# A keys matmul in 64-row halves, and probabilities written from ScalarE's queue

## What was changed

In the first self attention the scores of both token halves of a chunk go to one PSUM tile of two banks. Each token half takes two matmuls, one with features 0 to 63 and their 256 keys, one with features 64 to 127 and theirs, in different banks. They are issued on every second tick, copied by one ScalarE instruction of 1024 columns, and kept in two SBUF buffers of two ticks each instead of three of one. In `mixed` all value matmuls of a chunk come first and then all residual ones, which use only the 64 rows of `qT` and `wr` that hold the filled part, alternating between the lower and the upper 64 rows; in chunks 2 and 3 the columns of the output are arranged differently and the copy to `v` is two instructions. In the second self attention the eight writes of a tick's probabilities are issued by ScalarE as the last thing in tick n, and no longer by SyncE as the first thing in tick n + 1. Left out below are the places in `tops` and `replace` where `sS[:, n % 3, ...]` becomes `sS[:, n // 2 % 2, n % 2, ...]` and the wait `s_sS` counts pairs.

```diff
@@ -353,7 +353,8 @@
         qs, ve, r, nw = (sc.sb(n, [P, NT, TOTAL]) for n in ("q_sum", "q_var", "q_rstd", "q_newton"))
         mx, d8 = sc.sb("top8", [P, 2, 8, 8]), sc.sb("top8_shifted", [P, 2, 8, 8])
         s8, r8, nb = (sc.sb(n, [P, 2, 8]) for n in ("sum8", "one_by_sum8", "minus_top"))
-        rep, e, em, sS = (sc.sb(n, [P, k, 8 * NK]) for n, k in (("chosen", 2), ("probs", 2), ("kept", 3), ("scores", 3)))
+        rep, e, em = (sc.sb(n, [P, k, 8 * NK]) for n, k in (("chosen", 2), ("probs", 2), ("kept", 3)))
+        sS = sc.sb("scores", [P, 2, NT, 8 * NK])
         wT = sc.sb("wT", [P, PR, S])
         hk, hq = sc.sb("hk", [P, H // 2, S]), sc.sb("hq", [P, H // 2, S])
         ex, at = sc.sb("ex", [P, 4 * S]), sc.sb("at", [P, 2, 8, P])
@@ -362,7 +363,7 @@
         stats, mv = sc.sb("stats", [P, 2, NT, 6]), sc.sb("mean_var", [P, 2, NT, 2])
         lve, rstd, mr = (sc.sb(n, [P, 2, NT]) for n in ("ln_ve", "ln_rstd", "ln_mean_rstd"))
         power = sc.sb("ln_power", [P, NT])
-        score = [sc.ps(f"score{i}") for i in range(2)]
+        score = sc.ps("score", (P, 2, 512))
         turn, single = sc.ps("turned"), sc.ps("single")
         double = [sc.ps(f"double{i}", (P, 1024)) for i in range(2)]
         (s_set, s_xT, s_xTs, s_q, s_qb, s_sq, s_qs, s_ve, s_lnq, s_r0, s_nw, s_r, s_qn, s_qTp, s_qT, s_sc, s_sS, s_mx, s_rep, s_d8, s_e8, s_s8, s_r8, s_nb, s_e, s_un, s_em,
@@ -534,12 +535,18 @@
         def tensor(pe):
             pe.wait_ge(s_set, 2)
 
-            def scores(n):
-                b, c, t = n // NS, n % NS // 2, n % 2
+            def scores(m):
+
+                b, c = m // QC, m % QC
                 pe.wait_ge(s_qT, 3 * b + c // 2 + 1)
-                if n >= 2:
-                    pe.wait_ge(s_sS, n - 1)
-                nc.tensor.matmul(score[n % 2][:, :], qT[:, b % 2, c, t * P:(t + 1) * P], kblk[:, c % 4, :], start=True, stop=True).then_inc(s_sc, 1)
+                if m >= 1:
+                    pe.wait_ge(s_sS, m)
+                for t in range(NT):
+                    for i in range(2):
+                        r = slice(64 * i, 64 * i + 64)
+                        ins = nc.tensor.matmul(score[:, i, S * t:S * t + S], qT[r, b % 2, c, t * P:(t + 1) * P], kblk[r, c % 4, S * i:S * i + S],
+                                               start=True, stop=True)
+                ins.then_inc(s_sc, 1)
 
             def turn_kept(n):
                 pe.wait_ge(s_em, n + 1)
@@ -554,16 +561,21 @@
                 o = double[seat[use][0]]
                 pe.wait_ge(s_wT, NS * b + 2 * c + 2)
                 free(pe, use)
-                for a in range(4):
+                cells = [(t, a) for t in range(NT) for a in (0, 2, 1, 3)] if c in (2, 3) else [(0, a) for a in (0, 2, 1, 3)]
+                for t, a in cells:
+                    tok = slice(t * P, (t + 1) * P)
                     if c in (2, 3):
-                        for t in range(NT):
-                            to, tok = slice(512 * t + a * P, 512 * t + (a + 1) * P), slice(t * P, (t + 1) * P)
-                            nc.tensor.matmul(o[:, to], wT[:, 4 * c + a, tok], vblk[:, 4 * c + a, :], start=True, stop=False)
-                            ins = nc.tensor.matmul(o[:, to], qT[:, b % 2, c, tok], wr[:, a, :], start=False, stop=True)
+                        to = slice(512 * (a // 2) + S * t + P * (a % 2), 512 * (a // 2) + S * t + P * (a % 2) + P)
+                        nc.tensor.matmul(o[:, to], wT[:, 4 * c + a, tok], vblk[:, 4 * c + a, :], start=(t == 0 and a % 2 == 0), stop=False)
                     else:
-                        to = slice(a * S, (a + 1) * S)
-                        nc.tensor.matmul(o[:, to], vblk[:, (4 * c + a) % 16, :], wT[:, 4 * c + a, :], start=True, stop=False)
-                        ins = nc.tensor.matmul(o[:, to], wr[:, a, :], qT[:, b % 2, c, :], start=False, stop=True)
+                        nc.tensor.matmul(o[:, a * S:(a + 1) * S], vblk[:, (4 * c + a) % 16, :], wT[:, 4 * c + a, :], start=(a % 2 == 0), stop=False)
+                for t, a in cells:
+                    r, tok = slice(64 * (a // 2), 64 * (a // 2) + 64), slice(t * P, (t + 1) * P)
+                    if c in (2, 3):
+                        to = slice(512 * (a // 2) + S * t + P * (a % 2), 512 * (a // 2) + S * t + P * (a % 2) + P)
+                        ins = nc.tensor.matmul(o[:, to], qT[r, b % 2, c, tok], wr[r, a, :], start=False, stop=(t == 1 and a % 2 == 1))
+                    else:
+                        ins = nc.tensor.matmul(o[:, a * S:(a + 1) * S], wr[r, a, :], qT[r, b % 2, c, :], start=False, stop=(a % 2 == 1))
                 ins.then_inc(s_C, 1)
 
             def pairs(use):
@@ -641,26 +653,27 @@
                     if use[0] == "C":
                         mixed(use)
                 if 0 <= T + 2 < NS * NB:
-                    scores(T + 2)
+                    if T % 2 == 0:
+                        scores((T + 2) // 2)
                 for use in order.get((T, "single"), ()):
                     alone(use)
 
         def scalar(act):
             nc.scalar.preload_act_table_set("natural_log_exp_and_others")
 
-            def copy_scores(n):
-                act.wait_ge(s_sc, n + 1)
-                if n >= 3:
-                    act.wait_ge(s_rep, n - 2)
-                    act.wait_ge(s_e, n - 2)
-                nc.scalar.copy(sS[:, n % 3, :], score[n % 2][:, :]).then_inc(s_sS, 1)
+            def copy_scores(m):
+                act.wait_ge(s_sc, m + 1)
+                if m >= 2:
+                    act.wait_ge(s_rep, 2 * m - 2)
+                    act.wait_ge(s_e, 2 * m - 2)
+                nc.scalar.copy(sS[:, m % 2, :, :].rearrange("p t (i k) -> p i t k", i=2), score[:, :, :].rearrange("p i (t k) -> p i t k", t=NT)).then_inc(s_sS, 1)
 
             def probs(n):
                 act.wait_ge(s_nb, n + 1)
                 if n >= 2:
                     act.wait_ge(s_un, n - 1)
                 for k in range(8):
-                    ins = nc.scalar.activation(e[:, n % 2, k * NK:(k + 1) * NK], sS[:, n % 3, k * NK:(k + 1) * NK], ACT.Exp,
+                    ins = nc.scalar.activation(e[:, n % 2, k * NK:(k + 1) * NK], sS[:, n // 2 % 2, n % 2, k * NK:(k + 1) * NK], ACT.Exp,
                                                bias=nb[:, n % 2, k:k + 1], scale=1.0 / TINY)
                 ins.then_inc(s_e, 1)
 
@@ -691,7 +704,10 @@
                     if i in (2, 3):
                         if b >= 1:
                             act.wait_ge(s_AV, 4 * (b - 1) + 2 * (i - 2) + 2)
-                        nc.scalar.copy(v[:, :, 8 * (i - 2):8 * (i - 2) + 8, 0:DH], o[:, :].rearrange("p (t h e) -> p t h e", t=NT, e=DH)).then_inc(s_v, 1)
+                        for k in range(2):
+                            ins = nc.scalar.copy(v[:, :, 8 * (i - 2) + 4 * k:8 * (i - 2) + 4 * k + 4, 0:DH],
+                                                 o[:, 512 * k:512 * k + 512].rearrange("p (t h e) -> p t h e", t=NT, e=DH))
+                        ins.then_inc(s_v, 1)
                     else:
                         if hh(b, i) > 1:
                             act.wait_ge(s_hh, hh(b, i) - 1)
@@ -733,7 +749,8 @@
                 if (b := block_at(T, -12)) is not None:
                     rstd_q(b)
                 if 0 <= T + 1 < NS * NB:
-                    copy_scores(T + 1)
+                    if T % 2 == 1:
+                        copy_scores((T + 1) // 2)
                 if 0 <= T - 1 < NS * NB:
                     top_probs(T - 1)
                     probs(T - 1)
...
@@ -1925,13 +1942,6 @@
                                  skewed((eq, ek)[side][(k // 2) % 2], g, h0, 8)).then_inc((s_bq, s_bk)[side][k % 2], 16)
 
             for n in ticks:
-                if quad(n - 1):
-                    m = n - 1
-                    sp.wait_ge(s_exp, 4 * m + 4)
-                    for g in range(NG):
-                        lo, hi, _ = window(g)
-                        p0 = GR * (g % 4)
-                        sp.dma_start(skewed(es, g, 4 * (m % 4), 4), E[p0:p0 + GR, 4 * (m % 2):4 * (m % 2) + 4, g // 4, lo:hi]).then_inc(s_es[m % 2], 16)
                 if quad(n - 2):
                     m = n - 2
                     sp.wait_ge(s_es[m % 2], 16 * NG * (m // 2 + 1))
@@ -2194,6 +2204,12 @@
                     nc.scalar.copy(xT[:, s % 2, :, :], misc[:, :].rearrange("p (c k) -> p c k", c=DC)).then_inc(s_xTs, 1)
                 if quad(n + 4):
                     copy_rows(n + 4)
+                if quad(n):
+                    act.wait_ge(s_exp, 4 * n + 4)
+                    for g in range(NG):
+                        lo, hi, _ = window(g)
+                        p0 = GR * (g % 4)
+                        act.dma_start(skewed(es, g, 4 * (n % 4), 4), E[p0:p0 + GR, 4 * (n % 2):4 * (n % 2) + 4, g // 4, lo:hi]).then_inc(s_es[n % 2], 16)
 
         def vector(dve):
 
```

More of the change, by code:

```diff
@@ L749, in tops @@
             def tops(n):
-                dve.wait_ge(s_sS, n + 1)
+                dve.wait_ge(s_sS, n // 2 + 1)
```

(4 more changed lines are left out.)

## The computation

```python
# first self attention: 48 slots a token (16 heads, k, v and q), 16 features a slot
q = _ln((x @ Wq.T + bq).reshape(-1, 48, 16), gq, bq_ln)
scores = einsum('bnd,nkd->bnk', q, normalized_keys)          # 64 keys a slot
sc = softmax(scores where among the top 8, else -1e6)
out = einsum('bnk,nkd->bnd', sc, value) + q @ Wres.T + bres  # 32 features a slot
out = (out @ Wmem.T + bmem)                                  # 64 features a slot
hk, hv, hq = elu(k part) + 1, v part, elu(q part) + 1
lo = causal linear attention of hq, hk, hv, over its denominator
y = _ln(h + lo @ Wo.T, g_out, b_out)

# second self attention: 16 heads of 16 features
attn = softmax(q k^T + rows of q by relative position + rows of k by relative position)
out = attn v
S = attn summed over each of 63 relative positions           # 61 of them single diagonals
out = (out + S @ rpe_v_table) @ w_proj.T + b_proj
```

## Baseline

| | |
|---|---|
| time, median of 3 | 5614.97 us |
| profiled execution, its own time | 5616.89 us |
| its span | 5615.1 us |
| TensorE matmul busy, share of span | 4734.6 us, 84% |
| TensorE weight load busy | 3573.6 us, 64% |
| VectorE busy | 2942.3 us, 52% |
| ScalarE busy | 2929.2 us, 52% |
| GpSimd busy | 1851.3 us, 33% |
| mean granted TensorE clock | 0.922 |

### One profiled run, no edit

How to read it: one execution, slowest core, us unless ns; L and a number is a source line. 1 busy time by engine, 2 the same in 40 slices (tenths; PEclk the granted TensorE clock), 3 DMA queues, 4 the chain that set the end, 5 groups by cost and what they waited for, 6 DMA issues and landing times. The chain is left out here.

```text
span 5615.1 us, 113002 instructions
## 1 busy us (share of the span) xinstructions
PE 4734.6 (84%) x38113; PEld 3573.6 (64%) x38113; DVE 2942.3 (52%) x12817; ACT 2929.2 (52%) x6767; POOL 1851.3 (33%) x2230
## 2 busy tenths in 40 slices
PE   5899999996896899996599999958888885888794
PEld 3677777775554677774477777746666652555563
DVE  3666666673563344442344444437777772455224
ACT  1867677673564333331255555527777771445333
POOL 1666666664111244444111222101222221111443
PEclk6999999997898899998699999979999996999897
DMA  1000000000112111111388888833333322000224
GB/s 28 1 9 9 9 9 7 7 5 8 42 35 53 32 34 35 34 35 31 93 194 194 192 191 196 191 84 97 96 93 95 99 67 86 24 29 30 61 62 136
DMA packets 648520, 383.53 MB, mean 68 GB/s; under 512 B 276195, under 2 KB 633995, under 8 KB 647696
## 3 DMA queue, kind: packets, MB, share of 16 engines
q1 hardware_dynamic: 639088, 359.47, 24.9%
q0 software_dynamic: 8864, 16.83, 1.0%
HBM read 236.79 MB, written 141.19 MB: 67 GB/s over the span
## 5 line engine op out<-in xcount | busy, mean ns | idle before, releaser
L2564 ACT ACTIVATE xa_E<-xa_E,xa_neg_max 128x256 f32<-128x256 f32 x1024 | 436.9, 501 | 21.4 <-DVE xa_neg_max L2637 21.0
L2633 DVE CUSTOM_DVE_ANT_0 xa_E<-xa_scores,xa_mask 128x256 f32<-128x256 f32 x1024 | 371.9, 420 | 66.2 <-PE xa_scores L2498 64.4
L663 ACT ACTIVATE sa_probs<-sa_scores,sa_minus_top 128x64 f32<-128x64 f32 x1536 | 386.1, 342 | 0.2
L2145 ACT ACTIVATE sa_E<-sa_E,sa_top 128x256 f32<-128x256 f32 x512 | 218.3, 497 | 273.6 <-DVE sa_top L2215 273.6
L2484 PE MATMUL xa_turned<-xa_ident,xa_E 128*128 128x128 f32 x2048 | 286.1, 278 | 37.7 <-ACT xa_E L2564 26.8
L461 POOL TENSOR_TENSOR sa_kept<-sa_probs,sa_chosen 128x512 f32<-128x512 f32 x192 | 244.0, 1271 | 216.3 <-ACT sa_probs L663 206.5
L1477 POOL TENSOR_TENSOR ff_act<-ff_act,ff_masks 128x512 f32<-128x512 f32 x128 | 162.2, 1267 | 455.3 <-DVE ff_act L1645 455.3
L1638 DVE TENSOR_TENSOR ff_gate_up_second<-ff_gate_up_first,ff_change 128x512 f32<-128x512 f32 x128 | 88.0, 688 | 412.9 <-PE ff_change L1534 347.2
L763 DVE MATCH_REPLACE8 sa_chosen<-sa_top,sa_scores 128x64 f32<-128x64 f32 x1536 | 300.9, 209 | 0.3 <-issue 0.2
L2484 PEld LDWEIGHTS xa_turned<-xa_ident,xa_E 128*128 128x128 f32 x2048 | 227.9, 141 | 101.0 <-ACT xa_E L2564 64.8
L1051 DVE TENSOR_REDUCE ff_q_padded<-ff_scores 128x2 f32<-128x512 f32 x256 | 165.2, 688 | 220.0 <-PE ff_scores L1032 219.0
(11 more groups left out here) (532 smaller groups left out, 13435.3 us busy)
## 6 DMA issues: line engine op xcount, KB each, us to landing
xa_mask<-in_mask_Bx16xSxS_ff_dram SPq DMA_DIRECT2D x256, 256.0 KB, 3.0
rpe_q_rows<-sa_rows_out SPq DMA_DIRECT2D x64, 512.0 KB, 3.7
rpe_k_rows<-sa_rows_out SPq DMA_DIRECT2D x64, 512.0 KB, 5.4
sa_sums<-rpe_sums SPq DMA_DIRECT2D x64, 512.0 KB, 4.8
sa_bq<-rpe_q_rows SPq DMA_DIRECT2D x192, 94.0 KB, 4.2
sa_bk<-rpe_k_rows SPq DMA_DIRECT2D x192, 94.0 KB, 4.2
rpe_sums<-sa_E SPq DMA_DIRECT2D x384, 47.0 KB, 2.1
ff_x<-act SPq DMA_DIRECT2D x48, 256.0 KB, 3.4
```

The source lines that it names most:

```text
L663: ins = nc.scalar.activation(e[:, n % 2, k * NK:(k + 1) * NK], sS[:, n % 3, k * NK:(k + 1) * NK], ACT.Exp, bias=nb[:, n % 2, k:k + 1], sca ...
L2145: ins = nc.scalar.activation(E[:, 4 * (m % 2) + a, t, :], E[:, 4 * (m % 2) + a, t, :], ACT.Exp, bias=top[:, m % 2, a, t:t + 1])
L2564: ins = nc.scalar.activation(e, e, ACT.Exp, bias=ntop[:, n % 4, i, t:t + 1], scale=1.0)
L2633: nc.vector.tensor_tensor_reduce(out=E[:, n % 6, t, :], in0=s_bank[n % 4][:, t * S:(t + 1) * S], in1=mask[:, g % 4, i, t, :], scale=1.0, s ...
```

## A guess before measuring

TensorE was taken to set the first self attention's pace: some 165 us less work leaves about 915, at 89% share 1030 us, a gain of 137; with 5 us of loss allowed in the second, 5483 us, range 5435 to 5545.

## On the chip

Change in run time: -0.58%.

The kernel after takes 5582.88 us, the median of 4 runs (5576.27 to 5592.83), beside 5616.11 us before: a ratio of 0.9942, 95% interval [0.9924, 0.9961], a gain of 33 us. The profiled execution was the slowest of the four, 5592.83 us, its span 5591.1. What follows the second self attention lasted some 11 us longer in it than in the profiled execution of the kernel before, though nothing was changed there; why, no run shows.

A forecast was written before the change was run, and what follows sets the result against it.

The forecast's parts named there:

- the 64-row halves run side by side: First self attention, keys and residual matmuls: 64-row halves in different row groups overlap, 0.09 us each against 0.19 for 128 rows.
- the sum of the saving: First self attention, 16 sequences: shorter keys and residual matmuls take some 165 us from TensorE, leaving about 915.
- 85 for the keys: Keys matmuls, first self attention: 384 records at 0.54 us, about 0.22 saved each, 85 us.
- 57 and 25 for the residual matmuls: wr matmuls, 512 records each: 256 columns save about 0.11 us each, 57 us; 128 columns about 0.05, 25 us.
- the one from TensorE's busy time to the stage's: First self attention: TensorE stays first, share falls from 93% to about 89%; 915 / 0.89 is 1030 us, gain 137.
- the DMA issues would be absorbed: Second self attention: eight writes, 3.5 us a tick, move to ScalarE, which waits 4.3 us a tick for VectorE's maxima.
- the 5 us of loss allowed for: Second self attention: allowance of 5 us of loss for moving the writes to ScalarE, though held to be absorbed.
- the 225 us of the other way: Second self attention: 3.5 us of issuing lands in ScalarE's chain 64 times, 225 us, kernel about 5705; slower given 0.05.

## Looking back

### Why the prediction was wrong

**Faster was right, the size was not.** The forecast was 5483 us, 132 us faster, with a range from 5435 to 5545; measured were 5582.88 against 5616.11, 33 us faster, ratio 0.9942 [0.9924, 0.9961].

**That the 64-row halves run side by side held; the sum of the saving was too high.** The forecast took 165 us off TensorE: 85 for the keys, 57 and 25 for the residual matmuls. From start to start the keys went from 1.72 us for two ticks to 0.96 in half of the cases and 1.07 in the others, 0.70 saved on average, 96 times, 68 us; a residual chunk with 256 columns went from 3.46 to 2.79 or 2.89, 0.62 saved, 64 times, 40 us; one with 128 columns saved 0.70 us (3.58 to 2.88), 32 times, 22 us. That is 130 us. TensorE's busy time fell by 105. The difference lies in part in the lower clock, some 8 us, and in more waits, since before a wait the end of a matmul isn't covered by the next one (a keys matmul of 1.02 us has its successor start after 0.86); how the difference divides isn't measured. The Trainium skill, TensorEngine Tiling (Array Packing), section Theoretical Speedup, gives up to a factor of 2 where the contraction is at most 64; the keys show 1.72 / 0.96 = 1.8 at best and 1.72 / 1.07 = 1.6 otherwise.

**The step that failed was the one from TensorE's busy time to the stage's.** The forecast took TensorE, busy 93% of the stage, as its pace, and let the share fall to 89%; it fell to 86%. The stage has no single pace. Every sequence has two stretches. In one, of 29.3 us, GpSimd works for 22.2 us without a pause (Newton steps, scaling of q, first layer norm, gain, shift, residual), VectorE stands 3.2 us waiting for its result, and only then makes hq, for which TensorE waits. It takes 29.29 us before and 29.27 after, whatever TensorE has to do. TensorE's idle time in it grew from 4.7 to 9.4 us: 4.8 us a sequence were lost there. Only the other stretch, in which TensorE is never idle, is timed by TensorE, and went from 47.5 to 45.8 us. 1.7 us a sequence, 16 times, is 27 us, nearly all of the 31.5 that the stage gained.

**The main cause, shown by runs.** The shorter matmuls lie largely in a stretch that GpSimd, ScalarE and VectorE hold. With the residual matmuls alone in halves, which save 62 us of TensorE by the figures above, the kernel gained 6 us (ratio 0.9989). With VectorE's wait for GpSimd put behind the making of hq, the kernel before fell to 5510 us and the one after to 5482: moving the wait was worth 110 us to the kernel before, but the difference of 28 us stayed. With 4.5 us a sequence of GpSimd's work left out besides, the new matmuls gained another 41 us (5441) and the old ones 7 (5504), 38 and 2 by the ratios to the kernel before of the same time: then the matmul change is worth 62 us. A sequence took 64.2 against 68.6 us. Twice the gain from the same matmuls, by taking work off another engine, names GpSimd's run as one holder. Some 68 of the 130 us saved are still missing there. Most of that lies in TensorE's waits for ScalarE's copies, 28 us in 600, 3.0 a sequence, 48 in all; that was read from the trace and not tested by a run. No run either has the keys in halves without the paired hand-over of the scores, so how much of ScalarE's part comes with that pairing is open.

**The clock was left out, and its part is small.** After the wait for hq TensorE runs at 1.2 GHz (granted clock 0.50) for 7 to 10 us of each sequence. That cost 4.8 and 3.4 us in turn before, 4.1 on average, and 4.6 after, so some 8 us of the stage's gain went back. The Trainium skill, TensorE: Matmul & The Clock Gate, section HAM oscillation, says that a loop which makes TensorE wait in every round pays for the slow restart in every round. The trace agrees; with the wait gone the clock was 1.00 between 400 and 1000 us in both kernels.

**That the DMA issues would be absorbed held.** Eight issues of 0.45 us a tick fell into ScalarE's waits, which shrank from 180 to 95 us in 600. With only the writes moved the kernel took 5618.89 us against 5620.56, ratio 1.0001 [0.9991, 1.0011]; neither the 5 us of loss allowed for nor the 225 us of the other way were there.

### What to carry to other kernels

Before an engine's busy share is taken as the pace, cut one period of the loop at the points where that engine waits, however short the waits are: one wait of 4.4 us in 76.8 marked a stretch of 29 us that didn't depend on TensorE, and a saving counts only where the engine has no such wait behind it. The sign was in the kernel before: between 400 and 600 us TensorE stood 13.2 us waiting for VectorE's hq and for nothing else of size. The Trainium skill, Perfetto Trace Analysis, section Optimization Strategy, says of kernels whose most contended engine changes over time to find the gaps on that engine within the regime, and what blocks it there; in this trace the regimes are the two stretches of each sequence, 29.3 and 47.5 us. In an engine that works strictly in order, a wait for slow work of another engine belongs behind the work that the busiest engine needs next; here moving one such wait by a tick brought three times what the changed matmuls did.

### What the runs showed of the hardware

- A gap of 4.4 us (before) or 4.0 us (after) in TensorE's work cost about as much again: 3.4 or 4.8 us, and 4.6 us a sequence, at a granted clock of 0.50. With smaller gaps, up to 1.6 us, spread over the same sequences the clock stayed at 1.00.
- A pair of 64-row float32 matmuls of 256 columns in different rows and banks took little more than one 128-row matmul of 256 columns: 0.96 to 1.07 us for two pairs, 0.48 to 0.54 a pair, where the old residual chunk took 0.43 for each of its eight. The 128-row form of 512 columns that the two pairs replace took 1.72 for its two ticks.
- A DMA issue of these windows costs 0.44 us on SyncE's queue and 0.45 on ScalarE's, 3.6 us a tick, and 64 ticks of it changed the kernel's time by nothing that could be measured, because ScalarE had been waiting there anyway. With the writes on ScalarE's queue the issue of the following read on SyncE's took 1.44 us instead of 0.38; why, no run shows.
